# Setup of an attention kernel spread over two engines, and two key transfers ahead of the queries

## The chip, the core and the metric

The kernel runs on one core of a Trainium2 chip. The core has five engines with queues of their own: TensorE (PE, matmuls; its weight loads are PEld), VectorE (DVE), ScalarE (ACT), GpSimd (POOL) and SyncE (SP, which here issues most DMA transfers). The metric is the device time of one execution in microseconds (us). One execution was also taken by the hardware profiler; all rows shown come from it.

## What is computed

One pre-norm transformer layer over x with 16 sequences of 512 tokens and 128 channels:

```python
def attn(x, Wc_down, Wq_up, Wkv_up, Wc_proj):      # 16 heads of 8, one key/value head
    latent = x @ Wc_down
    q = (latent @ Wq_up).reshape(Bsz, Tlen, N_HEAD, HEAD_DIM)
    kv = latent @ Wkv_up
    k, v = (kv[..., :HEAD_DIM], kv[..., HEAD_DIM:])
    att = jnp.einsum('bthd,bsd->bhts', q, k) * scale
    att = softmax(where(causal, att, -inf))
    y = jnp.einsum('bhts,bsd->bthd', att, v).reshape(Bsz, Tlen, C)
    return y @ Wc_proj
x = x + attn(layernorm(x), ...)
x = x + ffn(layernorm(x), ...)     # round to 8 bits, times a ternary weight, plus bias
```

## The kernel before

The program works on one sequence (batch) at a time, in turns. In turn `it` four stages run side by side, each on another batch: q (layer norm, keys and queries of batch it), m (row maxima of the scores of batch it - 1), b (scores, exponentials and products of batch it - 2, the first units already in the turn before) and c (projection, second layer norm and the quantised product of batch it - 3). The turns run from -1 to 18, and each has twelve slots. Every engine walks the same slots in an order written out by hand; between engines there are only semaphores.

Queries and keys are split into three bf16 parts each, and the parts are laid out by DMA as rows of two operands: `q_rows[n]` (72 rows of parts, then 32 rows of one-hot places, then 3 rows of split maxima) and, for the keys, `k_rows[n]` for the scores and `k_max[n]` for the maxima. `k_max` holds the keys in eight prefixes (n = 0 to 7 in pairs) with causal masks in its rows 72 to 103, the constants `above`. Each of these tensors stands three times, as rings 0, 1 and 2, used in turn by the batches.

Line 338 loads x of batch 0. Setup on POOL (lines 754 to 786) writes identities, part_row, one_hot and above, one operation after another, each waiting for the one before. POOL's first layer norm operations (small_ln1, line 788 on) come behind that, then the constant rows of k_rows (line 780). DVE first fills v_ones, then computes the statistics of batch 0 (line 618). ACT loads the weights, copies the combined projections, issues two part_col transfers (line 524) and then scales x to xn (line 554).

In turn 0 PE transposes xn (line 464) and computes keys (Qk, line 468) and queries (Qq, line 472). ACT and DVE split them; POOL makes k2 and kf (lines 864, 866) and q2 and q3 (lines 871, 873). SP then issues, in this order: kf to k_rows (308), the near keys to k_max (309), four prefixes of growing width (313), nine query transfers (285), the load of x two batches ahead (324), and the split maxima of the batch before (277). At step 0 of a batch's maxima PE waits for all queries and all keys (lines 415, 416). The maxima have 48 steps; steps 0 to 7 of a half take two query tiles each with widths from 64 to 512 columns over both. DVE reduces each step (line 636), with the statistics of the next batch (618) and the residues k_r (687) and q_r (691) between them. The score matmuls begin with line 375, and the first of a half waits for the split maxima (line 372).

Of the kernel before, what the change touches and what calls it, by code (L numbers as in the profile page):

```python
# [6 lines left out]
BF16 = mybir.dt.bfloat16  # L7
# [92 lines left out]
def program(nc, x, w_down, w_q, w_kv, w_proj, w_tern, bias, act_scale, out):  # L100
    with ExitStack() as ctx:
# [19 lines left out]
        above = sb("above", [PAIR, NPAIR, PITCH], BF16)  # L121

# [70 lines left out]
        hot_moved = sem("hot_moved")  # L193
        x_loaded = sem("x_loaded")
# [13 lines left out]
        k_moved = sem("k_moved")  # L208
        max_ready = sem("max_ready")
# [22 lines left out]
        N_QKV, N_WEIGHTS = 3, 4  # L232
        N_GROUPS = TQ // NT
        PART_SET = 8
# [5 lines left out]
        N_K = 2 + NPAIR // 2  # L240
# [32 lines left out]
        def _(sp):  # L273
            def move_maxima(b, p, ring):
# [12 lines left out]
            def turn(it, ring):  # L287
                q, m, b, c = (on(it, s) for s in (has_q, has_m, has_b, has_c))
                if isinstance(it, int) and it == 0:
                    sp.wait_ge(pool_set, HOT_SET)  # L290
                    for n in range(RING):
                        sp.dma_start(q_rows[n][R_MASK:R_MASK + PAIR],
                                     one_hot[:, :].rearrange("p (h t) -> p h t", h=1).broadcast_to([PAIR, H, T])).then_inc(hot_moved, 16)
                    sp.wait_ge(pool_set, ABOVE_SET)
                    for n in range(RING):
                        sp.dma_start(k_max[n][R_MASK:R_MASK + PAIR], above[:, :, :]).then_inc(hot_moved, 16)
                    sp.wait_ge(pool_set, POOL_SET)
                    sp.wait_ge(hot_moved, 16 * N_HOT)
                if b:
                    move_maxima(it - 2, 1, (ring - 2) % RING)  # L300
                if q:
# [5 lines left out]
                    wait(sp, kf_done, it + 1)  # L307
                    sp.dma_start(k_rows[ring][0:KQ, :], kf[:, :]).then_inc(k_moved, 16)
                    sp.dma_start(k_max[ring][0:KQ, :, 0:PAIR],
                                 kf[:, :].rearrange("p (n t) -> p n t", n=NPAIR)[:, :, 0:PAIR]).then_inc(k_moved, 16)  # L310
                    for n in range(0, NPAIR, 2):
                        width = 2 * PAIR * (n + 2)
                        sp.dma_start(k_max[ring][0:KQ, n:n + 2, PAIR:PAIR + width],  # L313
                                     kf[:, 0:width].rearrange("p (n t) -> p n t", n=1).broadcast_to([KQ, 2, width])).then_inc(k_moved, 16)
# [23 lines left out]
            sp.dma_start(xa[:, 0], tokens(x[0])).then_inc(x_loaded, 16)  # L338

# [5 lines left out]
        def _(pe):  # L345
# [80 lines left out]
            def turn(it, ring):  # L426
                q, m, b, c = (on(it, s) for s in (has_q, has_m, has_b, has_c))
                rm, rb = (ring - 1) % RING, (ring - 2) % RING
                for slot in range(SLOTS):
# [3 lines left out]
                    if slot >= B_FROM and m:  # L433
                        steps = scores(it - 1, rm, slot - B_FROM)
                    next(steps, None)
# [60 lines left out]
                    if slot == 0 and isinstance(it, int) and it == 1:  # L496
                        pe.wait_ge(w_loaded, 16 * N_WEIGHTS)
                        pe.wait_ge(act_set, 2 + PARTS * PARTS + 2)
                        pe.wait_ge(hot_moved, 16 * N_HOT)
                        pe.wait_ge(pool_set, POOL_SET)  # L500
# [106 lines left out]
        def _(dve):  # L607
            for n in range(RING):
                dve.memset(v_ones[n][:, :, :, :], 0.0).then_inc(dve_set, 1)
            dve.wait_ge(dve_set, RING)  # L610
            for n in range(RING):
                for e in range(2):
                    dve.memset(v_ones[n][:, :, e, 16 * e + D:16 * e + 2 * D], 1.0).then_inc(dve_set, 1)
            dve.wait_ge(dve_set, 3 * RING)
# [35 lines left out]
            def turn(it, ring):  # L650
                q, m, b, c = (on(it, s) for s in (has_q, has_m, has_b, has_c))
                for at in [(slot, place) for slot in range(SLOTS) for place in range(4)]:
# [40 lines left out]

                    if isinstance(it, int) and it == FIRST_TURN and at == (8, 0):
# [47 lines left out]
        def _(pool):  # L742
# [18 lines left out]
            for n in range(2):  # L761
# [5 lines left out]
            done(pool.memset(one_hot[:, :], 0.0))  # L767
            keep(one_hot[:, :].rearrange("p (a g b) -> p a g b", a=TQ, b=PAIR // TQ), ALU.not_equal, 1.0, 0,
                 [[1, TQ], [0, T // PAIR], [TQ, PAIR // TQ]], -1)
            assert count[0] == HOT_SET  # L770
# [4 lines left out]
            for n in range(NPAIR):  # L775
                at = 2 * PAIR * (n + 1)
                keep(above[:, n, at:at + PAIR], ALU.is_ge, NEG, 0, [[-1, PAIR]], 1)
            assert count[0] == ABOVE_SET

            def set_up_rows():  # L780
                for n in range(RING):

# [129 lines left out]
```

## Time and profile before

| | |
|---|---|
| runs (median of 3) | 674.93 us (671.17 to 676.99) |
| profiled execution | 669.65 us, span 667.9 us |
| PE busy | 592.6 us, 89% |
| DVE busy | 493.4 us, 74% |
| POOL busy | 467.4 us, 70% |
| ACT busy | 444.4 us, 67% |
| DMA moved | 43.48 MB, mean 65 GB/s |

The span runs from the first to the last instruction; the execution's own time is 1.75 us longer. Busy shares are means over the whole span, and the stages at its start have other limits than the turns behind them. The granted clock of PE is given in tenths or as a share of full speed. A row of the chain of waits gives start, duration and what ran; "SPq" is time in which SP's queue issued a transfer, "DMA" the time until a transfer landed.

### The profile page before, as it was taken

To read this page: it belongs to the slowest core of one execution; us is meant where nothing else is said; L and a number is where in the kernel's file an instruction comes from. 1 tells how busy PE (TensorE), PEld (TensorE's weight loads), DVE (VectorE), ACT (ScalarE), POOL (GpSimd) and SP (SyncE) were. 2 spreads that over 40 slices of the span, in tenths; PEclk is the share of its full clock that TensorE was granted. 3 is DMA by queue.
4 is the path that set the end of the run, shared out by engine and by line. 5 is a ranking of instruction groups with operands and counts; after the bars stand their busy time and mean duration, and the time that the engine had idled before them with its cause. 6 is when DMAs were issued, how large, how long until landed. Compare 5 with 4: busy or idle time off the path is not lost.

```text
span 667.9 us, 13588 instructions
## 1 busy us (share of the span) xinstructions
PE 592.6 (89%) x4808; PEld 320.5 (48%) x4808; DVE 493.4 (74%) x1245; ACT 444.4 (67%) x894; POOL 467.4 (70%) x657
## 2 busy tenths in 40 slices
PE   1458989999899999999999999899999999999960
PEld 0224445555455555555555555455555555554330
DVE  3157767888888888887888888687888887878123
ACT  2202677776778686777768687577768687767741
POOL 7511675869777786868697887668697876758652
PEclk9995999999999999999999999899999999999995
DMA  6323040412213141404132221304132221300100
GB/s 157 84 74 111 3 131 5 116 36 81 69 44 93 34 118 24 129 19 122 30 97 56 64 83 39 102 19 125 28 102 51 66 60 37 93 18 19 34 17 16
DMA packets 83892, 43.48 MB, mean 65 GB/s; under 512 B 30672, under 2 KB 83728, under 8 KB 83728
## 3 DMA queue, kind: packets, MB, share of 16 engines
q1 hardware_dynamic: 82752, 42.34, 24.4%
q8 instruction: 38, 0.62, 0.4%
q10 hardware_dynamic: 1072, 0.27, 0.2%
q14 instruction: 30, 0.25, 0.1%
HBM read 8.66 MB, written 4.19 MB: 19 GB/s over the span
## 4 chain that ended last, share of the span: by engine, by line
PE 42%; SPq 14%; POOL 14%; ACT 12%; issue 7%; DMA 5%; DVE 5%; POOLq 0%; ACTq 0%; DVEq 0%
PE pv_ps L397 14%; PE max_ps L422 11%; ACT probs L533 8%; SPq L285 7%; POOL probs L825 6%; PE score_ps L375 5%; DMA q_rows<-m_parts 4%; SPq L313 4%; DVE neg_max L636 2%; PE score_ps L378 2%; PE aux_ps L468 2%; PE aux_ps L457 2%; ACT xqT L602 1%; POOL kf L866 1%; PE score_ps L382 1%
## 5 line engine op out<-in xcount | busy, mean ns | idle before, releaser
L636 DVE TENSOR_REDUCE neg_max<-max_ps 128x1 f32<-128x352 f32 (+15 forms) x768 | 377.4, 525 | 115.0 <-PE max_ps L422 111.5
L533 ACT ACTIVATE probs<-score_ps 128x512 f32<-128x512 f32 x640 | 346.0, 604 | 120.3 <-PE score_ps L375 102.4
L825 POOL TENSOR_SCALAR_AFFINE_SELECT probs<-probs 128x512 f32<-128x512 f32 x256 | 278.1, 1102 | 132.4 <-ACT probs L533 132.3
L422 PE MATMUL max_ps<-k_max,q_rows 104*128 104x32 bf16 (+15 forms) x1024 | 241.8, 302 | 12.6 <-DMA q_rows<-q 6.6
L397 PE MATMUL pv_ps<-probs,v_ones 128*32 128x512 f32 (+3 forms) x2048 | 178.5, 443 | 11.5 <-ACT y_raw L559 5.2
L422 PEld LDWEIGHTS max_ps<-k_max,q_rows 104*128 104x128 bf16 x1024 | 121.8, 148 | 129.6 <-DVE neg_max L636 76.3
L375 PE MATMUL score_ps<-q_rows,k_rows 107*128 107x512 bf16 x256 | 88.0, 386 | 7.7 <-DMA q_rows<-m_parts 7.6
L397 PEld LDWEIGHTS pv_ps<-probs,v_ones 128*32 128x32 f32 x2048 | 47.9, 109 | 77.8 <-issue 59.1
L378 PE MATMUL score_ps<-q_rows,k_rows 107*128 107x384 bf16 x256 | 78.3, 331 | 2.3 <-ACT probs L533 2.2
L379 PE MATMUL score_ps<-q_rows,k_rows 107*128 107x128 bf16 x256 | 56.0, 219 | 0.0
L382 PE MATMUL score_ps<-q_rows,k_rows 107*128 107x256 bf16 x256 | 40.8, 273 | 0.5 <-ACT probs L533 0.2
L378 PEld LDWEIGHTS score_ps<-q_rows,k_rows 107*128 107x128 bf16 x256 | 26.6, 104 | 27.0 <-ACT probs L533 15.8
L554 ACT ACTIVATE xn<-xa,ln 128x128 f32<-128x128 f32 x64 | 26.2, 487 | 16.4 <-POOL ln L800 16.4
L543 ACT ACTIVATE z<-x,ln 128x128 f32<-128x128 f32 x64 | 27.8, 486 | 11.9 <-POOL ln L833 11.9
L794 POOL TENSOR_TENSOR ln<-ln,half_neg 128x4 f32<-128x4 f32 x32 | 32.6, 1018 | 2.7
L375 PEld LDWEIGHTS score_ps<-q_rows,k_rows 107*128 107x128 bf16 x256 | 24.3, 101 | 20.8 <-ACT probs L533 11.0
L382 PEld LDWEIGHTS score_ps<-q_rows,k_rows 107*128 107x128 bf16 x256 | 22.8, 99 | 16.7 <-ACT probs L533 9.3
L379 PEld LDWEIGHTS score_ps<-q_rows,k_rows 107*128 107x128 bf16 x256 | 25.3, 99 | 11.0 <-issue 0.5
L883 POOL TENSOR_TENSOR x1b<-x,bias_sb 128x512 f32<-128x512 f32 x16 | 25.4, 1587 | 0.0
L464 PE MATMUL aux_ps<-ident,xn 128*128 128x128 f32 x64 | 11.8, 313 | 13.1 <-ACT xn L554 13.1
L864 POOL TENSOR_SCALAR k<-k_r,part_col 72x512 bf16<-72x512 f32 x16 | 11.1, 692 | 17.1 <-DVE k_r L687 17.1
L582 ACT COPY yT<-aux_ps 128x512 f32<-128x512 f32 x16 | 9.4, 587 | 19.1 <-PE aux_ps L452 19.1
(86 smaller groups left out, 550.0 us busy)
## 6 DMA issues: line engine op xcount, KB each, us to landing
q_rows<-q SPq DMA_DIRECT2D x144, 128.0 KB
xa<-in_L_attn_x_dram SPq DMA_DIRECT2D x16, 256.0 KB, 4.8
xr<-in_L_attn_x_dram SPq DMA_DIRECT2D x64, 64.0 KB, 2.4
out_dram<-o_sb SPq DMA_DIRECT2D x64, 64.0 KB, 2.1
k_max<-kf SPq DMA_DIRECT2D x16, 144.0 KB
k_max<-kf SPq DMA_DIRECT2D x16, 108.0 KB
q_rows<-one_hot SPq DMA_DIRECT2D x3, 512.0 KB, 6.7
q_rows<-m_parts SPq DMA_DIRECT2D x96, 8.0 KB, 2.8
```

Source lines behind the costliest of these rows:

```text
L285: sp.dma_start(q_rows[ring][row:KQ:PARTS * PARTS], part[:, :]).then_inc(q_moved, 16)
L375: s = pe.matmul(bank, kr[0:K_S, 0:128], q_rows[ring][0:K_S, 4 * hq + n, :], start=True, stop=True)
L378: pe.matmul(bank[:, :, 0:24], kr[0:K_S, 128:256], queries(n, 1), start=True, stop=True)
L379: s = pe.matmul(bank[:, :, 24:32], kr[0:K_S, 384:512], queries(n, 3), start=True, stop=True)
L382: s = pe.matmul(bank[:, 256 * e:256 * e + 256], kr[0:K_S, 256:384], queries(2 * n + e, 2), start=True, stop=True)
L397: s = pe.matmul(places(pv_ps[32 * r:32 * r + 32, :])[:, :, 8 * j:NTILE], v[:, j, hq % 2, :], heads[:, r, :, at:at + NTILE - 8 * j], start= ...
L422: s = pe.matmul(max_ps[:, k % 3, n * width:n * width + width], half[:, i:8 * T:NTILE], k_max[ring][0:K_MAX, n64, PAIR * second:PAIR * seco ...
L533: act.activation(probs[kind][:, 512 * n:512 * n + 512], score_ps[:, (ring + chunk) % 3], ACT.Exp, scale=SCALE).then_inc(exp_done, 1)
L543: act.activation(z[:, n, :], x1[:, n, :], ACT.Identity, bias=ln2[:, 3, n:n + 1], scale=ln2[:, 4, n:n + 1]).then_inc(z_done, 1)
L636: dve.tensor_reduce(neg_max[:, p, tiles[0]:tiles[0] + n], src, AX_X, ALU.max, negate=True).then_inc(max_done, 1)
L794: pool.tensor_tensor(ln[:, 2, :], ln[:, 0, :], half_neg[:, :], ALU.pow).then_inc(step, 1)
L825: pool.affine_select(out=v, in_=v, compare_op=ALU.is_ge, fill=0.0, base=0, pattern=[[0, 4], [1, TQ], [TQ, 8]], channel_multiplier=-1).then ...
```

## The change

The constants one_hot and above are no longer built on POOL. POOL makes a 32x32 causal tile `tri`; DVE clears above at the start of the program, waits for POOL's setup, and copies one_hot from the identity and the masks of above from tri, ahead of the statistics of batch 0. The constant rows of k_rows move from POOL to DVE, behind the first statistics, and so do the memsets of v_ones. A ring's constants are transferred separately: ring 0 at the start, rings 1 and 2 at the end of SP's key and query block of turn 0.

In every turn SP issues two of the six key transfers ahead of the queries, the near keys and the first prefix, and four behind them. PE waits for the first two and the queries at step 0, and for the other four at step 4 of the first half (`far_moved`). PE's waits for weights and constants in turns 1 to 3 stand at the start of the turn.

```diff
-        HOT_SET = PART_SET + 2
-        ABOVE_SET = HOT_SET + 2 + NPAIR
-        POOL_SET = ABOVE_SET + 3 * RING
-        N_HOT = 2 * RING
+        POOL_SET = PART_SET + 2
+        N_CONST = 5
+        N_HOT = 2
...
+            def move_constants(n):
+                sp.dma_start(q_rows[n][R_MASK:R_MASK + PAIR],
+                             one_hot[:, :].rearrange("p (h t) -> p h t", h=1).broadcast_to([PAIR, H, T])).then_inc(hot_moved, 16)
+                sp.dma_start(k_max[n][R_MASK:R_MASK + PAIR], above[:, :, :]).then_inc(hot_moved, 16)
+
+            def move_near_keys(it, ring):
+
+                wait(sp, kf_done, it + 1)
+                sp.dma_start(k_max[ring][0:KQ, :, 0:PAIR],
+                             kf[:, :].rearrange("p (n t) -> p n t", n=NPAIR)[:, :, 0:PAIR]).then_inc(k_moved, 16)
+                move_prefix(ring, 0, k_moved)
+
+            def move_far_keys(ring):
+                for n in range(2, NPAIR, 2):
+                    move_prefix(ring, n, far_moved)
+                sp.dma_start(k_rows[ring][0:KQ, :], kf[:, :]).then_inc(far_moved, 16)
...
+                    if isinstance(it, int) and it < RING:
+
+                        sp.wait_ge(rows_set, 3 * (it + 1))
+                    move_near_keys(it, ring)
                     move_queries(it, ring, q1, 0, q1_done)
                     move_queries(it, ring, q2, 1, q2_done)
                     move_queries(it, ring, q3, 2, q3_done)
+                    move_far_keys(ring)
+                if isinstance(it, int) and it == 0:
+                    for n in range(1, RING):
+                        move_constants(n)
...
             sp.dma_start(xa[:, 0], tokens(x[0])).then_inc(x_loaded, 16)
+            sp.wait_ge(const_set, N_CONST)
+            move_constants(0)
...
-                        wait(pe, k_moved, (b + 1) * 16 * N_K)
+                        wait(pe, k_moved, (b + 1) * 16 * N_NEAR)
+                    if tiles[0] == 8 and p == 0:
+                        wait(pe, far_moved, (b + 1) * 16 * N_FAR)
...
-            for n in range(RING):
-                dve.memset(v_ones[n][:, :, :, :], 0.0).then_inc(dve_set, 1)
...
+            dve.memset(above[:, :, :], 0.0).then_inc(const_set, 1)
+            dve.wait_ge(const_set, 1)
+            dve.wait_ge(pool_set, POOL_SET)
+
+            dve.tensor_copy(one_hot[:, :].rearrange("p (a g b) -> p a g b", a=TQ, b=PAIR // TQ),
+                            ident_b[0:PAIR, 0:PAIR].rearrange("p (g b a) -> p a g b", g=1, a=TQ).broadcast_to(
+                                [PAIR, TQ, T // PAIR, PAIR // TQ])).then_inc(const_set, 1)
...
+            def set_up_rows():
+                for n in range(RING):
+
+                    dve.memset(k_rows[n][64:96, :], 0.0).then_inc(rows_set, 1)
+                    dve.memset(k_rows[n][96:128, :], 1.0).then_inc(rows_set, 1)
+                    dve.wait_ge(rows_set, 3 * n + 2)
+                    dve.memset(k_rows[n][96:R_M, :], 0.0).then_inc(rows_set, 1)
...
+                    if isinstance(it, int) and it == FIRST_TURN and at == (3, 1):
+                        set_up_rows()
...
-            done(pool.memset(above[:, :, :], 0.0))
-            keep(above[:, :, 0:PAIR], ALU.is_ge, NEG, 0, [[0, NPAIR], [-1, PAIR]], 1)
...
+            done(pool.memset(tri[:, :], 0.0))
+            keep(tri[:, :], ALU.is_ge, NEG, 0, [[-1, PAIR]], 1)
+            assert count[0] == POOL_SET
```

The order of instructions shows it at three places. On POOL, from part_row at the end of its setup to the last layer norm operation of batch 0 (ln from mv), the order before is:

```order
L763 MEMSET part_row 1x24 [waits pool_set]
L767 MEMSET one_hot 32x512 [waits pool_set]
L751 AFFINE_SELECT one_hot<-one_hot 32x512 [waits pool_set]
L773 MEMSET above 32x4352 [waits pool_set]
L751 AFFINE_SELECT above<-above 32x8x32 [waits pool_set]
L751 AFFINE_SELECT above<-above 32x32 [waits pool_set] x8
L791 TENSOR_SCALAR ln<-mv 128x4 [waits ln1_aggr,pool_set]
```

and with the change:

```order
L806 MEMSET part_row 1x24 [waits pool_set]
L810 MEMSET tri 32x32 [waits pool_set]
L794 AFFINE_SELECT tri<-tri 32x32 [waits pool_set]
L817 TENSOR_SCALAR ln<-mv 128x4 [waits ln1_aggr,pool_set]
L818 TENSOR_SCALAR ln<-mv 128x4
```

The twelve operations on one_hot and above are gone from POOL, and two on tri stand in their place.

On DVE, from the start of the program to the wait for k1 of batch 0 (k_r), the order before begins:

```order
L609 MEMSET v_ones 128x256 x3
L613 MEMSET v_ones 128x4x8 [waits dve_set]
L613 MEMSET v_ones 128x4x8 x5
L618 BN_STATS st<-xa 128x6 [waits x_loaded,dve_set]
L618 BN_STATS st<-xa 128x6 x3
L624 BN_AGGR mv<-st 128x2 [waits ln1_stats]
L624 BN_AGGR mv<-st 128x2 x3
L696 TENSOR_SCALAR scale_sb<-scale_sb 128x1 [waits w_loaded]
```

and with the change:

```order
L628 MEMSET above 32x2176
L632 COPY one_hot<-ident_b 32x512 [waits pool_set,const_set]
L637 COPY above<-tri 32x8x32
L638 COPY above<-tri 32x7x32
L640 COPY above<-tri 32x32
L659 BN_STATS st<-xa 128x6 [waits x_loaded]
L659 BN_STATS st<-xa 128x6 x3
L665 BN_AGGR mv<-st 128x2 [waits ln1_stats]
L665 BN_AGGR mv<-st 128x2 x3
L645 MEMSET k_rows 32x256
L646 MEMSET k_rows 32x512
L648 MEMSET k_rows 8x256 [waits rows_set]
```

The constants stand ahead of the statistics, with a wait for POOL's setup; above's 4352 two-byte zeros are listed as 2176 elements. The memsets of k_rows (the last three rows come three times) and then of v_ones stand behind the statistics.

On SP, in turn 0, from the wait for kf to the load of x of batch 2 (xa), the order before is:

```order
L308 DMA k_rows<-kf 72x512 [waits kf_done,hot_moved,pool_set]
L309 DMA k_max<-kf 72x8x32
L313 DMA k_max<-kf 72x2x128
L313 DMA k_max<-kf 72x2x256
L313 DMA k_max<-kf 72x2x384
L313 DMA k_max<-kf 72x2x512
L285 DMA q_rows<-q 8x16x512 [waits q1_done]
L285 DMA q_rows<-q 8x16x512 [waits q2_done]
L285 DMA q_rows<-q 8x16x512 [waits q3_done]
L285 DMA q_rows<-q 8x16x512 x2
L324 DMA xa<-in_L_attn_x_dram 128x4x128 [waits ln1_stats]
```

and with the change (two more query transfers stand behind each of the three shown in both lists):

```order
L285 DMA k_max<-kf 72x8x32 [waits kf_done,rows_set]
L296 DMA k_max<-kf 72x2x128
L310 DMA q_rows<-q 8x16x512 [waits q1_done]
L310 DMA q_rows<-q 8x16x512 [waits q2_done]
L310 DMA q_rows<-q 8x16x512 [waits q3_done]
L296 DMA k_max<-kf 72x2x256
L296 DMA k_max<-kf 72x2x384
L296 DMA k_max<-kf 72x2x512
L292 DMA k_rows<-kf 72x512
L278 DMA q_rows<-one_hot 32x16x512
L280 DMA k_max<-above 32x4352
L339 DMA xa<-in_L_attn_x_dram 128x4x128 [waits ln1_stats]
```

Four key transfers have moved behind the queries, and the constants of rings 1 and 2 (the pair of one_hot and above twice) stand between them and the load of x. In later turns the same order holds without the constants.

## Rows read from the trace of the kernel before

**Rows 1.** The page: busy time of the engines; PE's granted clock in 40 slices.

```profile
PE 592.6 (89%) x4808; PEld 320.5 (48%) x4808; DVE 493.4 (74%) x1245; ACT 444.4 (67%) x894; POOL 467.4 (70%) x657
PEclk9995999999999999999999999899999999999995
```

**Rows 2.** Chain of waits, 0 to 70 us: start us, us, what.

```profile
15.26 1.66 ACT xn L554 x4
...
23.36 1.16 POOL kf L866
...
35.06 4.26 DMA q_rows<-q
...
39.37 0.62 PE max_ps L422 x6
...
46.02 1.17 POOL kf L866
...
59.95 3.55 DMA q_rows<-m_parts
```

**Rows 3.** Timeline, 0 to 62 us, DVE, POOL, ACT: start, us, what, idle before.

```profile
0.92 0.82 DVE L609 MEMSET v_ones<- 128x256 f32 x3 [0.92 <-PEq L900]
...
2.73 0.31 POOL L763 MEMSET part_row<- 1x48 f32 x2
...
4.00 0.87 DVE L618 BATCH_NORM_STATS2 st<-xa 128x6 f32<-128x128 f32 x4 [1.91 <-DMA xa<-in_L_attn_x_dram]
...
4.91 0.38 DVE L624 BATCH_NORM_AGGREGATE mv<-st 128x2 f32<-128x6 f32 x4
...
7.72 0.60 ACTq L524 DMA_DIRECT2D part_col<-part_row  x1
...
8.36 1.39 ACTq L524 DMA_DIRECT2D part_col<-part_row  x1
...
13.36 0.19 POOL L791 TENSOR_SCALAR ln<-mv 128x4 f32<-128x4 f32 x1
...
21.69 0.69 DVE L687 TENSOR_TENSOR k_r<-aux_ps,k 80x512 f32<-80x512 f32 x1 [11.70 <-ACT k L592]
```

**Rows 4.** The same timeline, transfers that SP's queue issues.

```profile
6.17 3.54 SPq L292 DMA_DIRECT2D q_rows<-one_hot  x3
...
26.47 3.29 SPq L313 DMA_DIRECT2D k_max<-kf  x4
...
29.80 5.88 SPq L285 DMA_DIRECT2D q_rows<-q  x9
...
35.72 0.52 SPq L324 DMA_DIRECT2D xa<-in_L_attn_x_dram  x1
```

**Rows 5.** The tile xa over the whole span: its transfers.

```profile
DMA to landing us min/median/max: 2.8/4.8/7.1
```

**Rows 6.** Timeline, 41 to 43 us and 0 to 62 us: first reductions, batch 2's statistics.

```profile
40.81 2.07 DVE L636 TENSOR_REDUCE neg_max<-max_ps 128x2 f32<-128x320 f32 x4
...
45.82 0.47 DVE L618 BATCH_NORM_STATS2 st<-xa 128x6 f32<-128x128 f32 x2
...
49.33 1.16 POOL L873 TENSOR_TENSOR q<-q_r,q 128x512 bf16<-128x512 f32 x1
```

**Rows 7.** The page: DMA issues, KB each, median us to landing.

```profile
q_rows<-one_hot SPq DMA_DIRECT2D x3, 512.0 KB, 6.7
...
k_max<-above SPq DMA_DIRECT2D x3, 272.0 KB, 5.1
```

**Rows 8.** Windows of 1 us: PE, PEld, DVE, ACT, POOL busy, PE clock, DMA share, GB/s.

```profile
19.00:20.00 1.00, 1.00 (x2) 0.15 (x2) 0.00 (x0) 0.00 (x0) 0.88 (x3) 1.00 0.74 157
20.00:21.00 1.00, 0.80 (x1) 0.00 (x0) 0.00 (x0) 0.09 (x1) 0.82 (x2) 1.00 0.01 0
```

**Rows 9.** Waits of PE, 50 to 64 us: us in total, times, longest.

```profile
PE score_ps L375 <- DMA q_rows<-m_parts: 0.5, 1, 0.5
```

**Rows 10.** Waits of the whole span.

```profile
PE score_ps L375 <- DMA q_rows<-m_parts: 7.6, 7, 3.0
```

More of the change, by code:

```diff
@@ L121, in program @@
         above = sb("above", [PAIR, NPAIR, PITCH], BF16)
+        tri = sb("tri", [PAIR, PAIR], BF16)
         wd_sb = sb("wd_sb", [128, LATENT], F32)
@@ L208, in program @@
         k_moved = sem("k_moved")
+        far_moved = sem("far_moved")
         max_ready = sem("max_ready")
@@ L288, in turn @@
                 q, m, b, c = (on(it, s) for s in (has_q, has_m, has_b, has_c))
-                if isinstance(it, int) and it == 0:
-                    sp.wait_ge(pool_set, HOT_SET)
-                    for n in range(RING):
[L292 to L298, printed above, removed]
                 if b:
@@ L306, in turn @@
                     apart(sp, it)
[L307 to L314, printed above, removed]
+                    if isinstance(it, int) and it < RING:
+                        sp.wait_ge(rows_set, 3 * (it + 1))
+                    move_near_keys(it, ring)
                     move_queries(it, ring, q1, 0, q1_done)
@@ L434, in turn @@
                         steps = scores(it - 1, rm, slot - B_FROM)
+                    if slot == 0 and isinstance(it, int) and it == 1:
+                        pe.wait_ge(w_loaded, 16 * N_WEIGHTS)
+                        pe.wait_ge(act_set, 2 + PARTS * PARTS + 2)
+                    if slot == 0 and isinstance(it, int) and 1 <= it <= RING:
+                        pe.wait_ge(hot_moved, 16 * N_HOT * (1 if it == 1 else RING))
+                        pe.wait_ge(rows_set, 3 * it)
                     next(steps, None)
@@ L495, in turn @@
                         s.then_inc(aux_filled, 1)
[L496 to L500, printed above, removed]
                     if m:
@@ L607, in _ @@
         def _(dve):
-            for n in range(RING):
-                dve.memset(v_ones[n][:, :, :, :], 0.0).then_inc(dve_set, 1)
[L610 to L614, printed above, removed]
+            dve.memset(above[:, :, :], 0.0).then_inc(const_set, 1)
[4 more added lines that the diff above has]
+                                [PAIR, TQ, T // PAIR, PAIR // TQ])).then_inc(const_set, 1)
+            mask = tri[:, :].rearrange("p (n c) -> p n c", n=1)
+            step = PITCH + 2 * PAIR
+            dve.tensor_copy(above[:, :, 0:PAIR], mask.broadcast_to([PAIR, NPAIR, PAIR])).then_inc(const_set, 1)
+            dve.tensor_copy(above[:, :, :].rearrange("p n c -> p (n c)")[:, 2 * PAIR:2 * PAIR + (NPAIR - 1) * step].rearrange(
+                "p (n c) -> p n c", c=step)[:, :, 0:PAIR], mask.broadcast_to([PAIR, NPAIR - 1, PAIR])).then_inc(const_set, 1)
+            dve.tensor_copy(above[:, NPAIR - 1, PITCH - PAIR:PITCH], tri[:, :]).then_inc(const_set, 1)
+            def set_up_rows():
[4 more added lines that the diff above has]
+                    dve.memset(k_rows[n][96:R_M, :], 0.0).then_inc(rows_set, 1)
+                for n in range(RING):
+                    dve.memset(v_ones[n][:, :, :, :], 0.0).then_inc(dve_set, 1)
+                dve.wait_ge(dve_set, RING)
+                for n in range(RING):
+                    for e in range(2):
+                        dve.memset(v_ones[n][:, :, e, 16 * e + D:16 * e + 2 * D], 1.0).then_inc(dve_set, 1)
+                dve.wait_ge(dve_set, 3 * RING)
             def stats(src, st, tiles, signal):
@@ L764, in _ @@
             assert count[0] == PART_SET
[L767 to L770, printed above, removed]
-            done(pool.memset(above[:, :, :], 0.0))
-            keep(above[:, :, 0:PAIR], ALU.is_ge, NEG, 0, [[0, NPAIR], [-1, PAIR]], 1)
[L775 to L781, printed above, removed]
-                    done(pool.memset(k_rows[n][64:96, :], 0.0))
-                    done(pool.memset(k_rows[n][96:128, :], 0.0))
-                    keep(k_rows[n][96:128, :], ALU.is_ge, 1.0, R_M - 96 - 1, [[0, T]], -1)
-                assert count[0] == POOL_SET
+            done(pool.memset(tri[:, :], 0.0))
+            keep(tri[:, :], ALU.is_ge, NEG, 0, [[-1, PAIR]], 1)
+            assert count[0] == POOL_SET
             def small_ln(mv, ln, step, b, per, aggr):
@@ L861, in turn @@
                         wait(pool, aux_free, aux_use(it, "Qk") + 1)
-                        wait(pool, k_moved, it * 16 * N_K)
+                        wait(pool, k_moved, it * 16 * N_NEAR)
+                        wait(pool, far_moved, it * 16 * N_FAR)
                         apart(pool, it)
```

11 lines of the change are left out of this document (8 added, 3 removed).

## The prediction

> **What bounds the kernel now.** I read the page's busy shares first, then the chain of waits of the first 70 us, then the timeline of DVE, POOL, ACT and SP there. Over the whole span PE is busy 89% of the time, DVE 74%, POOL 70% [rows 1]; in the steady turns PE sets the pace. The first 63.5 us are different: there the chain runs through one engine after another while PE waits [rows 2]. Its stations are: xn(0) starts on ACT at 15.26; kf(0) is done on POOL at 23.36 + 1.15 = 24.51; the last query transfer lands at 35.06 + 4.26 = 39.32; the maxima start on PE at 39.37; kf(1) is done at 46.02 + 1.17 = 47.19; the split maxima land at 59.95 + 3.55 = 63.50 and the first score matmul starts. Nothing before that depends on the steady turns, so what is saved there moves the rest of the program forward as a block.
>
> Two things fill this head. First, the statistics of batch 0 are ready at 4.91 + 0.38 = 5.29, but POOL takes them up at 13.36 only [rows 3]: it is building one_hot and above. Second, SP issues fifteen transfers between kf(0) and the first maximum.
>
> **The change, part by part.**
>
> *POOL and DVE setup.* POOL's setup now ends after part_row and a 32x32 tri. part_row ends at 2.73 + 0.31 = 3.04 [rows 3]. No row of POOL has tri's shape; I take 0.55 for memset, select and their gaps, between the 0.3 of two of part_row's memsets and 0.7, so pool_set stands at 3.6. DVE starts with the zeros of above. Its memset row is 0.82 / 3 = 0.273 us for 256 elements, 0.94 per ns [rows 3]. The order lists the new one as 32x2176: 2.3 us, from 0.92 to 3.25. DVE then waits for tri until 3.6. The four copies have 512, 256, 224 and 32 elements, 1024 in all: 1.1 us at the memset rate, 0.4 if each is as short as one of the four aggregates (0.38 in all [rows 3]). I take 1.2 with gaps, since the memset is nearest in elements: the constants are ready at 4.85.
>
> The Trainium skill (VectorE: DVE Perf Modes, section Zero memsets can be issued as uint32 (trn2)) says that a memset takes a cycle per element whatever the type, and that zeros of two bytes can be issued as four-byte elements, half as many. Were above still 4352 elements, the row's rate gives 4.6 us, the statistics come 1.95 later and xn(0) starts 1.0 later than below; no run here has shown such a memset yet.
>
> The statistics start at 4.85 in place of 4.00 and end 1.29 later, at 6.15; POOL's four small operations took 15.26 - 13.36 = 1.9, so they end at 8.05. ACT is then the later one. It issues two part_col transfers, at 7.72 for 0.60 and at 8.36 for 1.39 [rows 3]. The 1.39 ended at 9.75, just behind SP's three one_hot issues, at 6.17 + 3.54 = 9.71 [rows 4]. SP now issues two constants from 4.9 on, clear of it, so I take 0.60: ACT is free at 8.96 and **xn(0) starts at 9.0, 6.25 sooner** (5.5 if it stays at 1.39). kf(0) is done at 18.25.
>
> DVE's remaining setup (k_rows, v_ones) costs 3 x (256 + 512 + 256) elements for k_rows at 0.94 per ns, 3.3, then v_ones, whose large memsets took 0.82, six small ones and gaps: from 6.15 to about 11.5. It costs nothing, because DVE's next work, k_r(0), stood at 21.69 [rows 3] and is due at 21.69 - 6.25 = 15.4; with that cover gone it would be on the path one to one.
>
> *Order of SP's transfers.* A key transfer takes 3.29 / 4 = 0.82 to issue, nine queries 5.88 [rows 4]. From 18.3: two keys to 20.05, queries to 25.95, four keys to 29.35. The total is the same, so nothing later on SP moves. In front of it the last query landed 39.32 - 29.80 = 9.5 after the first issue, which gives 29.6 now; the first four steps of maxima can start there. Step 4 waits for the four late keys. The last of them is issued from 28.5: with xa's fastest landing of 2.8 [rows 5] it lands at 31.3, with the 4.26 of the last query behind its issue at 33.6. I take 31.5, since the queries ahead have drained by then. Before, the reduction of step 4 began at 40.81 [rows 6], behind two matmuls of about 0.3 (six of the first took 0.62 [rows 2]), so the step began at 40.5. **Step 4 is about 8.9 sooner**, and so are Qk(1) and kf(1), at 38.3.
>
> *What is late next.* In turn 0 SP now also issues the constants of rings 1 and 2 behind the late keys, and only then xa(2). It issued xa(2) at 35.72; now four constants at 3.54 / 3 = 1.2 each come first, 29.35 + 4.8 = 34.2: nearly the same time, while its reader comes 8.9 sooner. DVE wants xa(2) at 45.82 - 8.9 = 36.9 [rows 6]. The data ahead of it are 2 x (512 + 272) = 1568 KB [rows 7]. Before, three times 784 = 2352 KB went out from about 6.8 until the DMA fell quiet at 19.8 [rows 8], 181 KB per us; 1568 KB take 8.7, from 30.0 to 38.7, and xa(2), 256 KB, another 1.4: 40.1, say 40.0. The low bound is xa's fastest landing, 34.2 + 2.8 = 37.0; the high one 41.5, if the constants move only once the keys are in at 31.5. I take 40.0: three small transfers of split maxima, issued behind queries and an x, took 3.55 to land [rows 2], longer than xa's own 2.8, so they had not slipped past.
>
> The Trainium skill (DMA: Bandwidth & Descriptors, section Queues, rings and completion order) says that each DMA engine consumes a queue's descriptors in ring order. By this rule xa(2), on the same queue, comes behind all four constants, a stall of 3.1; were it not so, the lower bound of 0.1 would hold.
>
> Queued behind that wait on DVE are reductions of maxima, q_r(1), and through PSUM PE's maxima. So **the DVE and PE chain is 8.9 - 3.1 = 5.8 sooner** from there on (4.3 to 8.8). SP's own chain: q3(1) is done 49.33 + 1.16 - 45.82 = 4.7 behind the stalled statistics, at 44.7; q2 comes some 1.2 ahead of it at 43.5, when SP has been ready for it since 42.0. SP so loses 1.5 of 8.9 and the split maxima land at 63.50 - 7.4 = 56.1. PE had waited for them 0.5 [rows 9], so it is ready at 63.0 - 5.8 = 57.2. The first score starts at 57.2: **6.3 sooner**.
>
> *Steady turns.* PE waited for split maxima seven times, 7.6 us in all, once 3.0 [rows 10]. They leave SP at the same time as before, but the queries ahead of them start 3.4 earlier and should have drained; I take 1.5 of the 7.1 that lie behind the head (0 to 5).
>
> **Sum:** 6.3 + 1.5 = 7.8. The profiled execution took 669.65 (span 667.9): 661.85. The three runs shown have the median 674.93, from 671.17 to 676.99, all above it; off the median it is **667.1**.
>
> **Rivals.**
> *xa(2) is not late* (0.20). It lands at 37.0. For it: one of its transfers landed in 2.8. Against it: the drain above. The head then gives 63.0 - 8.8 = 54.2, 9.3 sooner; with 1.5 that is 10.8: 664.1.
> *The head stops at ACT* (0.15). Both part_col issues take 1.39, as they may if SP's constants come out beside them: 7.72 + 2.8 = 10.5 in place of 8.96. For it: that one long row. Against it: SP's constants should be out by 7.3. xn(0) and all behind it, xa(2) too, come 1.6 later: 7.8 - 1.6 = 6.2, 668.7.
> *A late landing more* (0.13). One wait as long as 3.0 where there was none, or a stretch at the lower of PE's clock levels, as the page shows about 50 to 67 us at 0.5, which is 1.2 GHz [rows 1], put at 4 in all: 7.8 - 4 = 3.8, 671.1. For it: both are in the trace of before. Against it: neither hangs on the head.
> *The late keys hold up the split maxima in every turn* (0.07; slower). Behind the queries the keys may drain more slowly than the queries did in their place; the split maxima queue right behind. About 15 turns follow, and seven already wait, so each us of delay costs up to 15. From 0.5 us a turn the gain of 7.8 is gone; at 1.0 it is 674.9 + 15 - 7.8 = 682.1, slower by over 1%. Against it: the same bytes, and DMA engines that now work while they idled.
>
> **How the numbers follow.** The forecast has 0.45. The range takes in the bounds of the xa(2) stall and of the steady turns (4.3 to 14 of gain) and cuts the far ends: 660.5 to 672.0, which leaves out the slower rival and the best of the fast. One per cent, 6.75, is about what a measurement of this kernel can tell from no change; it is 668.2. Three quarters of the forecast's chance, nearly all of the first rival's and a third of the next two's lie below: 0.60 faster, 0.36 same, 0.04 slower.
>
> **What would show it.** xn(0) near 9.0 and kf(0) near 18.3; the first maximum near 29.6 and step 4 near 31.5; a wait of DVE's statistics for xa of about 3 us near 37 to 40; the first score near 57; less than 7.6 us of waits for split maxima. It is wrong if ACT or part_col, not POOL, released xn(0) late, if DVE does not wait for xa(2), or if the part behind the first score takes longer than before.

## The result and the profile after

| | before | changed |
|---|---|---|
| median of 6 runs | 672.67 us (671.17 to 676.99) | 665.41 us (658.98 to 669.68) |
| ratio | | 0.9895 [0.9852, 0.9938] |
| profiled execution, its span | 669.65, 667.9 us | 662.45, 660.7 us |

Ratios, here and below, leave out runs that lie more than 1.5% above the fastest of their kernel; of the changed kernel's six these are two.

The span is 7.2 us shorter, where the forecast had 7.8. The page of the changed kernel answers to [rows 1]:

```profile
PE 591.8 (90%) x4808; PEld 320.4 (48%) x4808; DVE 495.8 (75%) x1259; ACT 444.0 (67%) x894; POOL 453.3 (69%) x638
PEclk9976999999999999999999989999999999999996
```

Only POOL's busy time moves by more than 2.5 us (467.4 to 453.3); what changed is when things happen. The timeline of the changed kernel, 0 to 62 us, answers to [rows 3, 4, 6] and to the stations of [rows 2]:

```profile
1.30 1.87 DVE L628 MEMSET above<- 32x2176 uint32 x1 [1.30 <-PEq L926]
...
3.34 0.20 POOL L794 TENSOR_SCALAR_AFFINE_SELECT tri<-tri 32x32 bf16<-32x32 bf16 x1
...
3.65 0.41 DVE L632 COPY one_hot<-ident_b 32x512 bf16<-32x512 bf16 x1 [0.48 <-POOL tri L794]
...
4.34 0.85 DVE L659 BATCH_NORM_STATS2 st<-xa 128x6 f32<-128x128 f32 x4
...
7.44 0.20 POOL L826 TENSOR_TENSOR ln<-ln 128x4 f32<-128x4 f32 x1
...
7.73 0.60 ACTq L544 DMA_DIRECT2D part_col<-part_row  x1
...
8.36 1.10 ACTq L544 DMA_DIRECT2D part_col<-part_row  x1
...
9.52 1.65 ACT L574 ACTIVATE xn<-xa,ln 128x128 f32<-128x128 f32 x4 [0.87 <-issue]
...
17.62 1.15 POOL L893 TENSOR_TENSOR kf<-k_r,k 72x512 bf16<-72x512 f32 x1
...
18.86 0.97 SPq L285 DMA_DIRECT2D k_max<-kf  x1
...
30.87 1.03 PE L441 MATMUL max_ps<-k_max,q_rows 104*128 104x32 bf16 x8 [3.86 <-DMA q_rows<-q]
...
32.27 1.69 PE L441 MATMUL max_ps<-k_max,q_rows 104*128 104x160 bf16 x8 [0.37 <-DMA k_rows<-kf]
...
33.65 1.43 SPq L280 DMA_DIRECT2D k_max<-above  x1
...
35.12 2.39 SPq L339 DMA_DIRECT2D xa<-in_L_attn_x_dram  x1
...
42.19 0.49 DVE L659 BATCH_NORM_STATS2 st<-xa 128x6 f32<-128x128 f32 x2 [4.31 <-DMA xa<-in_L_attn_x_dram]
```

Read it as a race that is won station by station and partly lost again: xn(0) starts 5.7 us sooner than before (9.52 for 15.26), the first maximum 8.5 sooner (30.87 for 39.37), and then DVE stands 4.31 us for x of batch 2. Its statistics start 3.6 sooner (42.19 for 45.82). The first score starts at 59.27, 4.3 sooner than the 63.55 of before; the rest of the 7.2 comes behind it. To follow that I use the start of the keys' matmul of a batch (Qk, line 493): that of batch 2 stands at 68.77 (74.19 before, 5.4 sooner), that of batch 15 at 546.30 (552.19 before, 5.9 sooner). The first scores and the Qk of batch 2, first before, then with the change:

```profile
63.55 1.03 PE L375 MATMUL score_ps<-q_rows,k_rows 107*128 107x512 bf16 x2 [0.46 <-DMA q_rows<-m_parts]
...
74.19 1.02 PE L468 MATMUL aux_ps<-xnT,wdkv 128*80 128x512 f32 x2
```

```profile
59.27 1.06 PE L392 MATMUL score_ps<-q_rows,k_rows 107*128 107x512 bf16 x2
...
68.77 1.02 PE L493 MATMUL aux_ps<-xnT,wdkv 128*80 128x512 f32 x2
```

The waits of the whole span and the tile xa answer to [rows 10] and [rows 5]:

```profile
PE score_ps L392 <- DMA q_rows<-m_parts: 6.2, 5, 2.1
...
DVE st L659 <- DMA xa<-in_L_attn_x_dram: 4.3, 1, 4.3
```

```profile
DMA to landing us min/median/max: 3.0/4.9/7.0
```

### The profile page after: what moved, and what is told of

The parts are those of the page before. It is cut to its first block, busy times and chain, and to the rows that moved or that the text cites. A ratio compares the mean times of both kernels' runs of the same rounds, so it can differ in the third digit from the quotient of the medians.

```text
span 660.7 us, 13592 instructions
## 1 busy us (share of the span) xinstructions
PE 591.8 (90%) x4808; PEld 320.4 (48%) x4808; DVE 495.8 (75%) x1259; ACT 444.0 (67%) x894; POOL 453.3 (69%) x638
## 4 chain that ended last, share of the span: by engine, by line
PE 30%; POOL 26%; ACT 14%; SPq 12%; issue 9%; DMA 4%; DVE 3%; ACTq 1%; POOLq 0%; DVEq 0%
POOL probs L851 14%; PE pv_ps L414 11%; ACT probs L553 10%; PE max_ps L441 7%; SPq L310 5%; PE score_ps L392 4%; DMA q_rows<-m_parts 3%; SPq L296 3%; POOL ln L820 3%; POOL kf L893 2%; DVE neg_max L677 1%; ACT xqT L622 1%; POOL k L891 1%; PE score_ps L395 1%; PE aux_ps L423 1%
## 5 line engine op out<-in xcount | busy, mean ns | idle before, releaser
L396 PEld LDWEIGHTS score_ps<-q_rows,k_rows 107*128 107x128 bf16 x256 | 25.1, 98 | 10.5
L423 PE MATMUL aux_ps<-ident,y_raw 128*128 128x128 f32 x128 | 19.3, 272 | 0.9 <-DVE o_sb L768 0.9
```

What stands on the lines that cost most here:

```text
L396: s = pe.matmul(bank[:, :, 24:32], kr[0:K_S, 384:512], queries(n, 3), start=True, stop=True)
```

## Experiments

The first theory after the result was the forecast's, resized: the setup and the key order bring the head forward, and the drain of the constants in front of xa(2) takes part of it back. Its rival: the key order does nothing that counts, and the time comes from the setup alone. A third theory came up with the runs: the turns, not the head, hold most of what can be won. The letters in the expectations only label theories; the sentence ahead of each run says in words what was at issue. All medians are set against the kernel before on the same chip.

**All keys ahead of the queries again, in the changed kernel.** Does the order of the keys count as long as xa(2) comes late?

```diff
                     move_near_keys(it, ring)
+                    move_far_keys(ring)
                     move_queries(it, ring, q1, 0, q1_done)
                     move_queries(it, ring, q2, 1, q2_done)
                     move_queries(it, ring, q3, 2, q3_done)
-                    move_far_keys(ring)
```

> The changed kernel with all six key transfers ahead of the queries again, so that only the setup differs from before. Theory A (the late load of x of batch 2 swallows what the key order gains in the head): the first maximum comes 14.8 us after kf(0) as before, near 33.6 in place of 30.87; step 4 near 34.8 in place of 32.27; DVE reaches the statistics of batch 2 near 40.4 and waits about 1.8 us in place of 4.3, since x still lands near 42.2; the first score stays near 59.5 and the span near 660.7, at most 1.5 more for split maxima that wait as in the kernel before. Rival B (the key order is worth its 2.5 us in the total): first score near 62, span near 663.2 or more.

665.03 us, 0.993 [0.9902, 0.9957], span 665.0. The first maximum came at 34.03, 3.2 later than in the changed kernel, but the wait for xa(2) shrank to 3.05 and the first score started at 60.60, 1.3 later. So what the order wins shrinks from 3.2 at the first maximum to 1.3 at the first score. The span is 2.9 shorter than before with the setup and the old order. It is also 4.3 longer than that of the changed kernel, where the first theory allowed 1.5 more at most; the rival had the span right (663.2 or more) and the first score too late (62). Most of the 4.3 lies behind the head: from Qk of batch 2 to that of batch 15 it takes 479.5 here (70.13 to 549.66) and 477.5 in the changed kernel, and the wait for split maxima is 6.9 for 6.2.

**The new key order alone, on the kernel before.**

```diff
-                    sp.dma_start(k_rows[ring][0:KQ, :], kf[:, :]).then_inc(k_moved, 16)
                     sp.dma_start(k_max[ring][0:KQ, :, 0:PAIR],
                                  kf[:, :].rearrange("p (n t) -> p n t", n=NPAIR)[:, :, 0:PAIR]).then_inc(k_moved, 16)
-                    for n in range(0, NPAIR, 2):
...
+                    move_prefix(ring, 0, k_moved)
...
                     move_queries(it, ring, q3, 2, q3_done)
+                    for n in range(2, NPAIR, 2):
+                        move_prefix(ring, n, far_moved)
+                    sp.dma_start(k_rows[ring][0:KQ, :], kf[:, :]).then_inc(far_moved, 16)
...
+                    if tiles[0] == 8 and p == 0:
+                        wait(pe, far_moved, (b + 1) * 16 * N_FAR)
...
```

> The kernel before with only the new order of the key transfers and PE's wait split in two; setup and constants as before. Theory A: no constants stand ahead of the load of x of batch 2, so DVE does not wait for it; step 4 comes about 2.5 us sooner (38.0 in place of 40.5), the first score near 61 in place of 63.5, and waits for split maxima fall from 7.6 to about 6.2; span near 664.5, ratio near 0.995. Rival B (the key order gives nothing by itself, the setup gives all): first score near 63.5, span 667 to 668, ratio 1.000.

661.45 us, 0.9857 [0.9815, 0.9898], span 658.4, some 6 us shorter than expected: at least as fast as the whole change. The rival falls. The head gains little (first score 61.91, 1.6 sooner than before), but PE waits far less for split maxima, 1.6 us in place of 7.6:

```profile
PE score_ps L380 <- DMA q_rows<-m_parts: 1.6, 3, 0.8
```

From Qk of batch 2 to that of batch 15 it takes 470.8 us (72.06 to 542.89), where the kernel before takes 478.0 and the changed one 477.5.

**x of batch 2 ahead of the constants of rings 1 and 2**, with all else as in the changed kernel: is the drain of the constants the stall?

```diff
-                if isinstance(it, int) and it == 0:
-                    for n in range(1, RING):
-                        move_constants(n)
...
                     sp.dma_start(xa[:, (ring + 2) % RING], tokens(x[it + 2])).then_inc(x_loaded, 16)
+                if isinstance(it, int) and it == 0:
+                    for n in range(1, RING):
+                        move_constants(n)
```

> The changed kernel with the load of x of batch 2 issued ahead of the constants of rings 1 and 2 instead of behind them. Theory A (that load is the last thing DVE waits for in the head): x lands near 34, DVE does not wait for it at 37.9, the chain of DVE and PE moves 4.3 us forward until the split maxima bind; first score near 55.3 in place of 59.5; span near 657.6, where the clock of PE, which stood at half until 60.7, gives back one us less. Rival B (another wait takes its place, the queries of batch 1 behind the constants): first score later than 58 and span within 1 us of 660.7.

662.09 us, 0.986 [0.9816, 0.9903], span 657.3. The timeline of this run:

```profile
30.20 0.52 SPq L336 DMA_DIRECT2D xa<-in_L_attn_x_dram  x1
...
37.78 0.47 DVE L659 BATCH_NORM_STATS2 st<-xa 128x6 f32<-128x128 f32 x2
...
55.98 1.03 PE L392 MATMUL score_ps<-q_rows,k_rows 107*128 107x512 bf16 x2 [0.93 <-DMA q_rows<-m_parts]
```

The issue takes 0.52 in place of 2.39, the statistics stand at 37.78 without a wait, and the first score comes 3.3 sooner than in the changed kernel. The constants were the stall.

**The same with all keys ahead.** What is the order of the keys worth in the head without the stall? (Both edits above together.)

> The load of x of batch 2 ahead of the constants, and all six key transfers ahead of the queries. Theory A: with the stall gone the key order is on the path: step 4 near 34.8, statistics of batch 2 near 40.4 without a wait, first score about 2.3 us later than with the new key order and x first (57.6 against 55.3); span 2 to 3 us more than there, near 660. Rival B (key order worth nothing in the head): the same first score and span as with the new key order and x first.

664.54 us, 0.9895 [0.9854, 0.9936], span 662.4. The first maximum stands at 34.27, the first score at 58.41, 2.4 later than with the new order. So the order brings 2.4 in the head when nothing stands behind it, 1.3 with the stall.

**The changed kernel and the key order alone, again**, to see whether the one really is no faster than the other.

> The changed kernel itself, beside the key order alone on one chip. Its head is fixed by waits and comes out as in its first profile: DVE waits 4.3 us for x of batch 2, first score near 59.5. Theory C (the head is the same each time, the turns behind it differ between executions by waits for split maxima, which the key order makes shorter and the setup leaves alone): ratio 0.986 to 0.992. Rival D (the whole change is worth less than its key order alone because something of the setup lengthens the turns): it stays slower than the key order alone by 0.4% or more on the same chip.

> The kernel before with only the new key order, again. Its profile had few waits for split maxima (1.6 us in place of 7.6) and a head only about 2 us shorter. Theory C: that was a lucky execution in part; waits for split maxima come out between 2 and 7 us, ratio 0.987 to 0.993, the same as the whole change within 0.4%. Rival D: waits again below 2.5 us, ratio 0.986 or lower, faster than the whole change.

The changed kernel: 667.19 us, 0.9887 [0.9829, 0.9946], waits for split maxima 7.9. The key order alone: 663.25 us, 0.986 [0.9816, 0.9905], waits 2.1 on PE. The intervals overlap, the waits of the two profiled executions of each do not: both times the changed kernel waits longer in its turns, and so its better head (first score 59.27 for 61.91) does not show in the end.

**Split maxima ahead of the late keys and the load of x, in every turn**, on top of xa(2) first. If the split maxima are late because they queue behind 396 KB of late keys and 256 KB of x, this ends their waits.

```diff
                     move_queries(it, ring, q3, 2, q3_done)
+                    if m:
+                        move_maxima(it - 1, 0, (ring - 1) % RING)
                     move_far_keys(ring)
...
-                if m:
+                if m and not q:
                     move_maxima(it - 1, 0, (ring - 1) % RING)
```

> The changed kernel with x of batch 2 ahead of the constants, and in every turn the three transfers of split maxima ahead of the four late keys and the load of x instead of behind them. They leave SP about 2 us sooner after kf. Theory C: the waits for split maxima (5.8 us with x first alone) fall below 2 us, the turns come close to 36.2 apart each, span near 652 to 654, ratio near 0.977. Rival E (the waits only change their name, the score matmuls wait for the maxima or the exponentials instead): span 656 or more.

**651.67 us, 0.9698 [0.9658, 0.9737]**, span 651.4. The trace has no wait of PE for split maxima left, and their tile shows why: here first the changed kernel's row, then this run's.

```profile
DMA to landing us min/median/max: 2.0/2.6/5.5
```

```profile
DMA to landing us min/median/max: 2.1/2.2/3.4
```

The edit does two things: the split maxima leave SP sooner, and they land sooner after that. The first is small. In the turn of the changed kernel with the longest wait (2.1 us), SP issues those of the first half at 381.55, 0.86 behind the last operation on them on POOL (380.69), and the last of them lands 5.5 after its issue; with this edit they go out 0.03 behind POOL, at most, in every turn. And the key order alone, which issues them up to 1.5 behind POOL in its steady turns but has them landed in at most 3.9, waits 1.6 in all. So the landing is the larger part.

The turns from batch 2 to 15 take 468.7 (65.84 to 534.50), steps of 36.2 from batch 3 on. The executions of this kernel lie between 650.98 and 653.16; those of the changed kernel spread over 10.7 us. That the late landings made the spread is likely, not shown.

**The same with the part_col transfers on SP.** Is it ACT that holds xn(0)?

```diff
+            sp.wait_ge(pool_set, PART_SET)
+            for n in range(2):
+                sp.dma_start(part_col[:, n:n + 1], part_row[0:1, n]).then_inc(part_moved, 16)
             sp.wait_ge(const_set, N_CONST)
             move_constants(0)
...
-            act.wait_ge(pool_set, PART_SET)
-            for n in range(2):
-                act.dma_start(part_col[:, n:n + 1], part_row[0:1, n]).then_inc(part_moved, 16)
```

> The same, and the two part_col transfers issued by SP at its start instead of by ACT ahead of xn(0). If ACT is what xn(0) waited for in the changed kernel (free at 9.46, layer norm ready at 7.65), xn(0) starts near 8.7 in place of 9.52 and the whole program moves 0.8 us forward; if it does not start sooner, something other than ACT's queue holds it.

**650.77 us, 0.9678 [0.9641, 0.9715]**, span 649.4, the fastest version here. Its timeline:

```profile
3.06 1.28 SPq L358 DMA_DIRECT2D part_col<-part_row  x2
...
8.43 1.73 ACT L576 ACTIVATE xn<-xa,ln 128x128 f32<-128x128 f32 x4
```

xn(0) starts at 8.43 for 9.52: ACT's two issues had held it, by 1.1.

**Addresses.** `tri` takes 64 bytes a partition ahead of other tensors, so the changed kernel's tensors lie elsewhere. Is that why its turns wait more than those of the key order alone? One kernel has `tri` allocated last, the other is the key order alone with an unused tensor in its place.

```diff
-        tri = sb("tri", [PAIR, PAIR], BF16)
...
+        tri = sb("tri", [PAIR, PAIR], BF16)
```

> The changed kernel with tri allocated behind all other tensors instead of in their midst: tri takes 64 bytes of each partition, and every tensor allocated behind it, the operands of queries and keys among them, had moved by 64 bytes against the kernel before; here they stand where they stood. Nothing else differs. Theory F (the place of the tensors makes the transfers of the turns slower: the loads of x landed in 4.9 us at the median and PE waited 6 to 8 us for split maxima in two profiles of the changed kernel, against 4.2 and 2 us with the key order alone): waits for split maxima fall to about 2 us, ratio near 0.980. Rival G (something else of the setup, or chance): waits stay at 6 or more, ratio 0.987 to 0.991. Either way the head stays as it is: xn(0) near 9.5, DVE waits about 4.4 us for x of batch 2.

> The key order alone on the kernel before, with an unused 64-byte tensor in the place where the change puts tri. Theory F: waits for split maxima rise from about 2 us to 6 or more, and the ratio from 0.986 to about 0.991. Rival G: waits near 2 us, ratio near 0.986.

660.94 us, 0.983 [0.9777, 0.9882], and 664.91 us, 0.992 [0.9885, 0.9954]. The times move the way addresses would have it; the waits hardly do: 5.8 with `tri` last (changed kernel: 6.2 and 7.9), 3.5 with the pad (key order alone: 1.6 and 2.1). The intervals of each kernel and its partner overlap, and from Qk of batch 2 to that of batch 15 the turns take 476.6 with `tri` last (changed kernel 477.5) and 472.5 with the pad (key order alone 470.8). Why the turns of the changed kernel wait longer than those of the key order alone stays open.

**What the stall and the setup are worth in quiet turns.** On the version with early split maxima, once with the constants still ahead of xa(2), and once with the setup of before (its edit is the key order alone plus the early split maxima).

```diff
                     move_far_keys(ring)
+                if isinstance(it, int) and it == 0:
+                    for n in range(1, RING):
+                        move_constants(n)
...
-                if isinstance(it, int) and it == 0:
-                    for n in range(1, RING):
-                        move_constants(n)
```

> The changed kernel with the split maxima ahead of the late keys in every turn, but with the constants of rings 1 and 2 ahead of x of batch 2 as the change has them. The turns behind the head should be as quiet as with x first, so that the price of the stall at x shows by itself. Theory A: DVE waits about 4.4 us for x again, Qk(2) comes 2.4 to 3.5 us later than with x first (65.8), span near 654.5 (651.4 with x first), executions within 3 us of each other. Rival B (the stall is made good behind the head): span within 1 us of 651.4.

> The kernel before with its setup left on GpSimd, the new key order and the split maxima ahead of the late keys. Against the same with the new setup and x first (span 651.4, Qk(2) at 65.8) this shows what the new setup is worth once the turns are quiet. Theory A: xn(0) starts at 15.2 in place of 9.5; Qk(2) near 71.7, span near 657 (5.5 to 6 us more), ratio near 0.979. Rival D (the new setup is worth less than 3 us even then): span 654 or less, ratio below 0.975.

With the constants first: 656.23 us, 0.9768 [0.9727, 0.9809], span 654.4, and the wait is back:

```profile
42.67 0.49 DVE L661 BATCH_NORM_STATS2 st<-xa 128x6 f32<-128x128 f32 x2 [4.47 <-DMA xa<-in_L_attn_x_dram]
```

Qk of batch 2 stands 4.3 later than without (70.19 for 65.84), the span is 3.0 longer, the median 4.6. With the setup of before: 657.88 us, 0.9794 [0.9757, 0.9831], xn(0) at 15.23, Qk of batch 2 at 70.94, 5.1 later, the span 4.8 longer and the median 6.2. The Qk of batch 2 with the new setup, with the constants first, and with the setup of before:

```profile
65.84 1.02 PE L495 MATMUL aux_ps<-xnT,wdkv 128*80 128x512 f32 x2
```

```profile
70.19 1.02 PE L495 MATMUL aux_ps<-xnT,wdkv 128*80 128x512 f32 x2
```

```profile
70.94 1.02 PE L477 MATMUL aux_ps<-xnT,wdkv 128*80 128x512 f32 x2
```

So the new setup is worth about 5 to 6 us, the order of constants and x 3 to 4.6, and in the changed kernel the second eats most of the first.

## Why the prediction came out as it did

The ratio of 0.9895 answers to a forecast of 667.1 for a median of 674.93, which is 0.9884. That the sum held is in part luck: two of its terms did not, and their errors cancel, 4.3 in the head for 6.3, and 2.9 behind it for 1.5.

*Setup on POOL and DVE: as forecast, with small errors.* pool_set came at 3.54 (forecast 3.6). The memset of above began at 1.30, not 0.92, and took 1.87, not 2.3: 2176 elements are 1.16 per ns, more than the 0.94 of the 256-element row [rows 3]; a fixed part of some 0.06 us in each instruction would account for both (an estimate from these two rows). The four copies ended at 4.42 (4.85 forecast), so ln was done at 7.64, 0.4 sooner than the 8.05 forecast. The Trainium skill (VectorE: DVE Perf Modes, section Zero memsets can be issued as uint32 (trn2)) agrees with the row: two-byte zeros went out as half as many four-byte elements.

*ACT sets xn(0): the step held, its price was low.* The second part_col issue took 1.10, not 0.60, though SP had issued its two constants long before and the x of batch 1 (5.98 to 7.95) just before it; what lengthened it was not tried. xn(0) started at 9.52, between the forecast's 9.0 and the rival's 10.5. The run with part_col on SP shows that ACT was the later one. The sign of being wrong that names ACT does not go with the sum, which has ACT as the later one itself; it can only mean the kernel before, where POOL did release xn(0):

```profile
15.26 1.65 ACT L554 ACTIVATE xn<-xa,ln 128x128 f32<-128x128 f32 x4 [6.61 <-POOL ln L800]
```

*Order of the keys: 0.8 to 1.3 late.* The first key issue took 0.97, not 0.82, and the first maximum stood at 30.87 (29.6), step 4 at 32.27 (31.5, within its bounds): the keys issued behind the queries landed in time for it but for 0.37.

*xa(2): the wait held, its size missed; this is the largest miss of the head.* The prediction saw the constants in front of xa(2) and a stall, and put the landing at 40.0, at most 41.5, the stall at 3.1. It landed at 42.17 and the stall was 4.31. The forecast let the constants move from 30.0 on, beside the keys. The windows of the changed kernel (busy times of PE, PEld, DVE, ACT and POOL, PE clock, DMA share, GB/s) show the queue at work without a pause until then:

```profile
30.00:32.00 2.00, 1.01 (x8) 0.63 (x8) 0.76 (x4) 0.00 (x0) 0.00 (x0) 1.00 0.68 166
32.00:34.00 2.00, 1.73 (x9) 1.44 (x10) 1.60 (x4) 0.00 (x0) 0.00 (x0) 1.00 0.86 190
34.00:36.00 2.00, 2.00 (x5) 0.51 (x4) 0.91 (x3) 0.30 (x1) 0.00 (x0) 1.00 0.95 199
36.00:38.00 2.00, 1.32 (x5) 0.54 (x4) 1.85 (x4) 0.39 (x1) 0.69 (x2) 1.00 0.86 189
38.00:40.00 2.00, 0.92 (x3) 0.14 (x1) 0.00 (x0) 0.58 (x1) 1.15 (x1) 1.00 0.97 211
40.00:42.00 2.00, 0.00 (x0) 0.00 (x0) 0.00 (x0) 0.00 (x0) 0.00 (x0) 0.54 0.65 138
```

Reckoned as its high bound did, from the moment the keys are in (32.27) with the same 181 KB per us: 32.27 + 8.7 + 1.4 = 42.4, and 42.17 was measured. The bytes nearly fit: the windows from 32 to 42 moved 1.85 MB, and constants and x are 1824 KB, 1.87 MB. So that bound's mechanism was the likely one, and the bound itself was low because the keys came 0.8 later. The Trainium skill (DMA: Bandwidth & Descriptors, section Queues, rings and completion order) speaks for this: each DMA engine consumes a queue's descriptors in ring order. The trace agrees: issued behind the constants, xa(2) landed 7.05 after its issue, issued ahead of them 3.8 after.

*First score: 59.27, not 57.2,* 4.3 sooner for 6.3, which is the sum of the steps above.

*Steady turns: the term missed.* The waits for split maxima fell from 7.6 to 6.2, which looks like the forecast's 1.5. But of the 7.6, 0.5 lay ahead of the first score and 0.7 behind Qk of batch 15; between, it is 6.4 for 6.2, and the turns there are only 0.5 shorter (477.5 for 478.0). That the queries start earlier made the split maxima land hardly earlier (2.6 us at the median for 2.8, 5.5 at most for 6.1): a load of x issued at 381.04 took 6.5 to land, and the split maxima behind it cost 2.1:

```profile
388.39 1.01 PE L392 MATMUL score_ps<-q_rows,k_rows 107*128 107x512 bf16 x2 [2.08 <-DMA q_rows<-m_parts]
```

Such a wait costs more than it lasts. After PE had stood idle, its clock was at 0.5 (1.2 GHz) from 388.3 to 391.7, with PE busy nearly throughout:

```profile
386.00:388.00 2.00, 0.32 (x3) 0.08 (x1) 2.00 (x4) 1.05 (x3) 1.81 (x3) 1.00 0.29 81
388.00:390.00 2.00, 1.60 (x7) 0.50 (x11) 0.40 (x2) 0.98 (x2) 1.32 (x1) 0.58 0.00 0
390.00:392.00 2.00, 2.00 (x18) 0.71 (x11) 0.38 (x1) 0.10 (x1) 0.00 (x0) 0.57 0.03 8
```

From one Qk to the next that turn takes 39.90, 3.7 more than 36.2. The longest wait of the kernel before, 3.0, has the same stretch behind it (430.1 to 433.6) and a turn of 40.86. The version with early split maxima has neither between Qk of batch 2 and of batch 15.

*What else came behind the head.* The first score to Qk of batch 2 takes 9.50 for 10.64, 1.1 less, and Qk of batch 15 to the end 114.40 for 115.71, 1.3 less (0.7 of it that wait). The 1.1 goes with PE's clock, of which the forecast made only a part of its third rival: before, the stretch at 0.5 lasted until 68.3, 4.8 us into the scores, and now until 60.6, 1.4 into them. It had fallen in 40 to 42, while PE stood idle behind DVE's wait (the window above), and rose after PE had been busy throughout:

```profile
58.00:60.00 2.00, 2.00 (x8) 1.34 (x8) 1.42 (x3) 0.49 (x2) 0.00 (x0) 0.50 0.00 0
60.00:62.00 2.00, 2.00 (x10) 0.95 (x9) 1.29 (x3) 1.93 (x5) 0.00 (x0) 0.84 0.00 0
62.00:64.00 2.00, 1.98 (x15) 1.02 (x12) 2.00 (x4) 2.00 (x5) 1.10 (x1) 1.00 0.00 0
```

*The rivals.* xa(2) was late, so the first fell; its 54.2 for the first score was too early as well, since with x ahead of the constants PE waited 0.93 for split maxima and started at 55.98. ACT did stop the head by 0.5, a third of the second rival's price. The late keys did not hold up the split maxima more than the queries had in their place; that rival fell too. What no rival held is that three small transfers, sent ahead of keys and x, can bring about as much again as the change did (0.9895 to 0.9768 with the stall still in place): the prediction treated these waits as a remainder of 7.6 us, while without them, and without the clock's fall behind the longest, the turns are 9.3 shorter (478.0 to 468.7).

## What to carry to other kernels

When a change brings a chain forward, its gain ends at the first transfer that still stands where it stood: list what is queued ahead of that transfer, with its KB, and let it drain only from the landing of what lies ahead of it. A small transfer that gates the busiest engine goes ahead of bulk in the same queue; moving three of 8 KB ahead in every turn took the ratio from 0.986 to 0.9698. And a gain in the head can hide in the noise of the turns, so quiet the turns first and measure the head's edits on top.

## What the runs showed of the hardware

SP's issue of the same x took longer behind more queued data: that of batch 2 took 0.52 us ahead of the constants of two rings (1568 KB) and 2.39 behind them.

PE's pace does not show in the clock's row where the profile holds no record of the clock. In the second execution of the changed kernel the row reads 1.00 over the whole head, but the first clock record of that profile starts at 62.2 us. Ahead of it the score matmuls of 512 columns have the length that they have at 0.5 (0.63, as in the kernel before at 65.09), and later 0.38:

```profile
60.86 0.63 PE L392 MATMUL score_ps<-q_rows,k_rows 107*128 107x512 bf16 x1
...
69.14 0.38 PE L392 MATMUL score_ps<-q_rows,k_rows 107*128 107x512 bf16 x1
```

In the first execution, whose clock came back from 0.50 to 1.00 at 60.6, the same matmul took 0.38 at 60.74 already. Its first clock record starts at 36.7, and ahead of that its row reads 1.00 too, while two Qk matmuls took 2.00 for batch 0 (13.07) and 1.91 for batch 1 (33.75), and 1.02 for batch 2 at 1.00. These lengths say that PE ran at the lower level, 1.2 GHz, through most of the head. So the duration of one known matmul is worth a look beside the clock's row.
